# A mixture-of-experts combine with the slots on the partitions instead of the tokens

### What does this kernel compute?

```python
def moe(x, norm_g, norm_b, slot_g, slot_b, scale, slot_embeds, Wg, bg, Wu, bu, Wd, bd):
    x = _layernorm(x, norm_g, norm_b)                           # here (2, 2048, 128)
    se = _layernorm(slot_embeds, slot_g, slot_b) * scale        # (16, 64, 128): 1,024 slots
    logits = jnp.einsum('bnd,esd->bnes', x, se)
    dispatch = jax.nn.softmax(logits, axis=1)                   # over the tokens
    combine = jax.nn.softmax(logits.reshape(x.shape[0], x.shape[1], -1), axis=-1)   # over the slots
    slots = jnp.einsum('bnd,bnes->besd', x, dispatch)
    gate = jax.nn.gelu(jnp.einsum('besd,edf->besf', slots, Wg) + bg[None, :, None, :], approximate=False)
    up = jnp.einsum('besd,edf->besf', slots, Wu) + bu[None, :, None, :]
    eout = jnp.einsum('besf,efo->beso', gate * up, Wd) + bd[None, :, None, :]
    eout = eout.reshape(eout.shape[0], -1, eout.shape[-1])
    return jnp.einsum('bns,bso->bno', combine, eout)

x = x + ssm(_layernorm(x))
x = x + moe(_layernorm(x))
x = x + linear_attention(_layernorm(x))
x = x + moe(_layernorm(x))
return x
```

### Which lines change?

A step is now one block of 128 slots for a group (chunk) of 512 tokens, so there are 64 steps in each combine, written out without a loop. The logits come out with slots on partitions and tokens along the free dimension, and their exponentials are used as weights of the output product as they are: the transposes are gone. The maximum over the slots is taken in matmuls of its own (`max_logit`, tokens on partitions, high parts only), turned into a row by a matmul with an fp16 identity, and written to row 0 of `xT`, where the slot operand holds 16 (`UNIT`), so that the logit matmuls subtract it; what row 0 held before is added through the bias `c.sc` of the exponentials. ScalarE takes each exponential twice, once to fp16 and once to fp32; the low half is their difference, made by VectorE for even steps and by POOL for odd ones. A column of ones in `eo` gives the sum of the softmax, and the high parts' product with the low part of `eo` is added in PSUM, into the same columns. `finish` divides and adds to x on VectorE for two tiles at a time. Output is stored two tiles at a time. `c.sel` is dropped and `c.sc` made in its stead in the state space stage.

Lines taken out of the old combine stand in the kernel above and are left out here.

```diff
@@ -508,7 +508,7 @@
         def out_high(j, pj):
             act.wait_ge(self.out_transposed, j + 1)
-            nc.scalar.copy(self.eo[:, :, j, 0, :], self.OB[pj][:, :, :]).then_inc(self.out_hi, 1)
+            nc.scalar.copy(self.eo[:, :, j, DM:2 * DM], self.OB[pj][:, :, :]).then_inc(self.out_hi, 1)
         if self.exists(j, 1):
             gelu(j + 1, 1 - pj, 0)
@@ -556,7 +556,7 @@
         def out_low(j, pj):
             dve.wait_ge(self.out_hi, j + 1)
-            nc.vector.tensor_tensor(self.eo[:, :, j, 1, :], self.OB[pj][:, :, :], self.eo[:, :, j, 0, :], ALU.subtract)\
+            nc.vector.tensor_tensor(self.eo[:, :, j, 0:DM], self.OB[pj][:, :, :], self.eo[:, :, j, DM:2 * DM], ALU.subtract)\
                 .then_inc(self.out_lo, 1)
         if self.exists(j, 1):
@@ -604,6 +604,7 @@
         agg_ready, totals, inv_ready, spread, scaled_ready = (
             sem("agg_ready"), sem("totals"), sem("inv_ready"), sem("spread"), sem("scaled_ready"))
         slots_out, slots_hi, slots_low = sem("slots_out"), sem("slots_hi"), sem("slots_low")
+        ones_ready = sem("ones_ready")
         tokens = Tokens(nc, c, ctx, f"{name}_tok", xh, xT)
         experts = Experts(nc, c, ctx, f"{name}_exp", sT, eo, LB, MB, AG)
         block = ctx.enter_context(nc.Block(no_gpsimd_drain=True))
@@ -896,6 +897,7 @@
                     .then_inc(low_pool, 1)
             chain(pool, tokens.zero, nc.gpsimd.memset(tokens.xn[:, :, :, 0:1], UNIT), 1)
+            nc.gpsimd.memset(eo[:, :, :, 2 * DM:2 * DM + 1], 1.0).then_inc(ones_ready, 1)
             pool.wait_ge(tokens.rows.scales_ready, 1)
             for g in range(tokens.HALF):
                 tokens.normalise_on_gpsimd(tokens.HALF + g)
@@ -910,9 +912,13 @@
             for j in range(-1, SB + 1):
                 experts.on_gpsimd(pool, j)
             pool.wait_ge(experts.hid_lo, NE)
+            pool.wait_ge(ones_ready, 1)
 def moe_combine(nc, c, name, xT, eo, store):
@@ -920,155 +926,256 @@
         def sem(what):
             return nc.alloc_semaphore(f"{name}_{what}")
...
+        def sb(what, shape, dt=F32):
+            return ctx.enter_context(nc.sbuf_tensor(f"{name}_{what}", shape, dt))
+        def pb(what):
+            return ctx.enter_context(nc.psum_tensor(f"{name}_{what}", [P, 512], F32))
+        SUBS = 4
+        NC = BATCH * SEQ // (SUBS * P)
+        STEPS = NC * SB
+        UNITS = 2 * SUBS
+        LEAD, RING, BANKS, OBANKS = 2, 4, 3, 3
+        eh, el = sb("eh", [P, RING, 512], F16), sb("el", [P, RING, 512], F16)
+        e32 = sb("e32", [P, 2, 512])
+        mx, nmx = sb("mx", [P, SUBS, 2]), sb("nmx", [P, SUBS], F16)
+        id16 = sb("id16", [P, P], F16)
+        rs = sb("rs", [P, 2, 2, 1])
+        LB = [pb(f"L{i}") for i in range(BANKS)]
+        MB = [pb(f"M{i}") for i in range(2)]
+        OB = [pb(f"O{i}") for i in range(OBANKS)]
+        seC = c.seD[:, 0, :]
+        xf = c.x[:, :, :, :].rearrange("p b t d -> p (b t) d")
+        logits, exp_hi, exp_done = sem("logits"), sem("exp_hi"), sem("exp_done")
+        low_dve, low_pool, summed = sem("low_dve"), sem("low_pool"), sem("summed")
+        max_logits, maxed, peak_ready, turned, row_ready = (
+            sem("max_logits"), sem("maxed"), sem("peak_ready"), sem("turned"), sem("row_ready"))
+        pair_done, inverse_ready, x_ready, stored = sem("pair_done"), sem("inverse_ready"), sem("x_ready"), sem("stored")
+        unit_row, id16_ready = sem("unit_row"), sem("id16_ready")
         block = ctx.enter_context(nc.Block(no_gpsimd_drain=True))
...
+        def on_pool(n):
+            return n % 2 == 1
+        def count(which, n):
+            return sum(1 for m in range(n + 1) if on_pool(m) == which)
+        def wait_low(eng, n):
+            if on_pool(n):
+                eng.wait_ge(low_pool, count(True, n))
+            else:
+                eng.wait_ge(low_dve, count(False, n))
+        def wait_bank_read(eng, n):
+            if on_pool(n):
+                eng.wait_ge(exp_done, n + 1)
+            else:
+                eng.wait_ge(low_dve, count(False, n))
+        def tokens(ch):
+            return slice(ch * SUBS * P, (ch + 1) * SUBS * P)
+        def max_units(n):
+            return [(ch, u) for ch in range(1, NC) for u in range(UNITS)
+                    if n == max(SB * ch - 12 + u, u // 2 - LEAD)]
+        def turn_step(ch):
+            return SB * ch - 4
+        def pair_bank(ch, pair):
+            return OB[(2 * ch + pair) % OBANKS]
         @block.tensor
         def _(pe):
...
+            def max_logit(ch, u):
+                i, s, h = UNITS * ch + u, u // 2, u % 2
+                wait(pe, maxed, i - 1)
+                if u == 1:
+                    wait(pe, row_ready, ch)
+                tok = slice((ch * SUBS + s) * P, (ch * SUBS + s + 1) * P)
+                nc.tensor.matmul(MB[i % 2][:, :], xT[:, 0, tok], c.seh[:, h * 512:(h + 1) * 512],
+                                 start=True, stop=True).then_inc(max_logits, 1)
+            def keep_busy(times):
+                for _ in range(times):
+                    nc.tensor.matmul(OB[2][:, 0:2 * P], c.seh[:, 0:P], c.seh[:, 0:2 * P], start=True, stop=True)
+            def turn(ch):
+                pe.wait_ge(peak_ready, ch + 1)
+                for s in range(SUBS):
+                    last = nc.tensor.matmul(MB[1][0:1, s * P:(s + 1) * P], nmx[:, s:s + 1], id16[:, :],
+                                            start=True, stop=True)
+                last.then_inc(turned, 1)
+            def logit(n):
+                ch, k = n // SB, n % SB
+                bank = LB[n % BANKS]
+                if n >= BANKS:
+                    wait_bank_read(pe, n - BANKS)
+                if n == 0:
+                    pe.wait_ge(unit_row, 1)
+                if k == 0:
+                    pe.wait_ge(row_ready, ch + 1)
+                sl, tok = slice(k * P, (k + 1) * P), tokens(ch)
+                nc.tensor.matmul(bank[:, :], seC[:, sl], xT[:, 0, tok], start=True, stop=False)
+                nc.tensor.matmul(bank[:, :], c.selD[:, sl], xT[:, 0, tok], start=False, stop=False)
+                nc.tensor.matmul(bank[:, :], seC[:, sl], xT[:, 1, tok], start=False, stop=True).then_inc(logits, 1)
+            def collect(n):
+                ch, k = n // SB, n % SB
+                b, r = ch * BATCH // NC, n % RING
+                pe.wait_ge(exp_hi, n + 1)
+                for pair in range(2):
+                    bank = pair_bank(ch, pair)
+                    if k == 0:
+                        wait(pe, x_ready, 2 * ch + pair - OBANKS + 1)
+                    for q in range(2):
+                        tok = slice((2 * pair + q) * P, (2 * pair + q + 1) * P)
+                        out = bank[:, 2 * q * P:(2 * q + 1) * P + 1]
+                        nc.tensor.matmul(out, eh[:, r, tok], eo[:, b, k, DM:2 * DM + 1],
+                                         start=(k == 0 and q == 0), stop=False, skip_group_check=True)
+                        nc.tensor.matmul(out[:, 0:P], eh[:, r, tok], eo[:, b, k, 0:DM],
+                                         start=False, stop=False, skip_group_check=True)
+                    if pair == 0:
+                        wait_low(pe, n)
+                    for q in range(2):
+                        tok = slice((2 * pair + q) * P, (2 * pair + q + 1) * P)
+                        last = nc.tensor.matmul(bank[:, 2 * q * P:(2 * q + 1) * P + 1], el[:, r, tok],
+                                                eo[:, b, k, DM:2 * DM + 1], start=False,
+                                                stop=(k == SB - 1 and q == 1), skip_group_check=True)
+                    if pair == 0 and k == SB - 1:
+                        last.then_inc(pair_done, 1)
                 last.then_inc(summed, 1)
-            periods(pe, ((logit, 1), (transpose, 0), (collect, -1)), STEPS)
+            for u in range(UNITS):
+                max_logit(0, u)
+                keep_busy(2)
+            pe.wait_ge(id16_ready, 1)
+            turn(0)
+            keep_busy(4)
+            for n in range(-LEAD, STEPS):
+                if n >= 0 and n + LEAD < STEPS:
+                    logit(n + LEAD)
+                for ch, u in max_units(n):
+                    max_logit(ch, u)
+                if n < 0:
+                    logit(n + LEAD)
+                    continue
+                collect(n)
+                ch = n // SB + 1
+                if ch < NC and n == turn_step(ch):
+                    turn(ch)
         @block.vector
         def _(dve):
...
+            def peak(ch, u):
+                i, s, h = UNITS * ch + u, u // 2, u % 2
+                if u == 0:
+                    wait(dve, peak_ready, ch)
+                dve.wait_ge(max_logits, i + 1)
+                nc.vector.tensor_reduce(mx[:, s, h:h + 1], MB[i % 2][:, :], AX.X, ALU.max).then_inc(maxed, 1)
+                if u == UNITS - 1:
+                    dve.wait_ge(maxed, i + 1)
+                    wait(dve, turned, ch)
```

(129 more changed lines are left out.)

### What did one profiled run look like?

The page is one execution under the profiler, slowest core; times in us unless marked ns, Lnnn a source line. Parts: engine busy times, 40 slices in busy tenths (PEclk is TensorE's granted clock), DMA queues, the critical chain, the costliest instruction groups (busy, mean ns, idle before and its releaser), DMA issues. The chain is left out here.

```text
span 937.9 us, 19033 instructions
## 1 busy us (share of the span) xinstructions
PE 835.2 (89%) x5563; PEld 562.4 (60%) x5563; DVE 675.6 (72%) x1567; ACT 580.9 (62%) x1365; POOL 423.5 (45%) x388
## 2 busy tenths in 40 slices
PE   2659999997689999899998799998689999899998
PEld 1437877776334446667776466664334446667776
DVE  5747777776766653678888499999766663678886
ACT  2847666764267767767666555542367667667665
POOL 2148888886752222401111499997752212301111
PEclk9669999999799999999999799999799999999999
DMA  5010111110000000000000000000000000000000
GB/s 148 1 34 18 52 34 34 35 49 17 1 1 1 1 1 1 2 1 0 0 0 1 0 1 0 0 0 1 0 1 1 1 1 1 2 12 18 20 20 22
DMA packets 18794, 12.48 MB, mean 13 GB/s; under 512 B 3460, under 2 KB 18232, under 8 KB 18744
## 3 DMA queue, kind: packets, MB, share of 16 engines
q1 hardware_dynamic: 16040, 9.23, 3.5%
q0 software_dynamic: 544, 2.10, 0.8%
q10 hardware_dynamic: 2160, 0.53, 0.3%
HBM read 9.76 MB, written 2.10 MB: 13 GB/s over the span
## 5 line engine op out<-in xcount | busy, mean ns | idle before, releaser
L1025 POOL TENSOR_TENSOR x_res<-x_res,moe_comb_part 128x128 f32 (+1 forms) x64 | 29.2, 456 | 211.1 <-DVE x_res L1008 211.1
L895 POOL TENSOR_TENSOR moe_disp_el<-moe_disp_e,moe_disp_eh 128x512 f16<-128x512 f32 x42 | 48.5, 1155 | 152.4 <-ACT moe_disp_e L848 152.4
L777 DVE TENSOR_REDUCE moe_disp_mx<-moe_disp_M 128x1 f32<-128x512 f32 x128 | 83.1, 685 | 37.8 <-PE moe_disp_M L670 37.8
L1045 ACT CAST moe_comb_eh<-moe_comb_T 128x512 f16<-128x512 f32 x128 | 68.7, 589 | 65.1 <-PE moe_comb_T L963 65.1
L986 DVE TENSOR_REDUCE moe_comb_nmx<-moe_comb_L 128x1 f32<-128x1024 f32 x64 | 78.3, 1224 | 32.3 <-PE moe_comb_L L953 32.3
L845 ACT ACTIVATE moe_disp_eh<-moe_disp_L 128x512 f16<-128x512 f32 x128 | 76.4, 597 | 28.9 <-PE moe_disp_L L660 28.2
L972 PE MATMUL moe_comb_O<-moe_eo,moe_comb_eh 128*128 128x256 f16 x512 | 91.2, 273 | 0.0
L974 PE MATMUL moe_comb_O<-moe_eo,moe_comb_el 128*128 128x128 f16 x512 | 87.8, 219 | 0.0
L786 DVE TENSOR_TENSOR moe_disp_el<-moe_disp_L,moe_disp_eh 128x512 f16<-128x512 f32 x86 | 58.5, 684 | 38.6 <-ACT moe_disp_L L851 38.6
L993 DVE TENSOR_TENSOR moe_comb_el<-moe_comb_T,moe_comb_eh 128x512 f16<-128x512 f32 x128 | 82.4, 685 | 2.8 <-ACT moe_comb_eh L1045 2.7
L1765 PE MATMUL att_CUM<-att_kv,upto 128*128 128x360 f32 (+1 forms) x192 | 79.0, 507 | 1.4 <-DVE att_w L1878 0.6
(11 more groups left out here) (324 smaller groups left out, 2372.2 us busy)
## 6 DMA issues: line engine op xcount, KB each, us to landing
x_res<-in_x_dram POOLq DMA_DIRECT2D x2, 1024.0 KB, 11.8
ssm_ew<-in_Wg SPq DMA_DIRECT2D x16, 128.0 KB, 2.0
ssm_ew<-in_Wu SPq DMA_DIRECT2D x16, 128.0 KB, 2.1
ssm_ew<-in_Wd SPq DMA_DIRECT2D x16, 128.0 KB, 2.2
out<-x_res SPq DMA_DIRECT2D x32, 64.0 KB, 1.6
se_nat<-in_slot_embeds ACTq DMA_DIRECT2D x1, 512.0 KB, 5.6
wp_nat<-in_in_proj_w SPq DMA_DIRECT2D x1, 384.0 KB
wout_nat<-in_out_proj_w SPq DMA_DIRECT2D x1, 128.0 KB
```

The lines of the kernel that those rows point to most:

```text
L777: last = nc.vector.tensor_reduce(mx[:, j, c4:c4 + 1], MB[i % 2][:, :], AX.X, ALU.max).then_inc(maxed, 1)
L1045: nc.scalar.copy(eh[:, b, 4 * g:4 * g + 4, :], TB[g][:, :, :]).then_inc(hi_ready, 1)
```

### What were the times without the change?

| | |
|---|---|
| time, median of 3 runs | 942.2 us (940.88 to 942.61) |
| time of the profiled execution, its span | 939.93 us, 937.9 us |
| TensorE matmul busy | 835.2 us (89%) |
| TensorE weight load busy | 562.4 us (60%) |
| VectorE busy | 675.6 us (72%) |
| ScalarE busy | 580.9 us (62%) |
| POOL busy | 423.5 us (45%) |
| mean granted TensorE clock | 0.958 |

### What did the forecast say?

The prediction took TensorE to bound the combine: 22.5 us saved over 16 groups, less 4 us for slower starts and 1.5 us for stalls, gives 17 us less. It forecast 925 us, range 915 to 937.

### Faster or slower?

New time over old: 0.989, so faster.

| | before | after |
|---|---|---|
| time, median (lowest to highest) | 941.54 us (939.21 to 942.61), 4 runs | 930.72 us (929.88 to 932.16), 4 runs |
| span of the profiled execution | 937.9 us | 929.1 us |
| TensorE matmul busy | 835.2 us | 826.6 us |
| VectorE busy | 675.6 us | 639.9 us |
| ScalarE busy | 580.9 us | 598.8 us |

The kernel became faster: the ratio is 0.989, with a 95% interval of 0.9867 to 0.9913, or 10.8 us by the medians. The two profiled spans differ by 8.8 us.

A forecast was written before the change was run, and what follows sets the result against it.

The forecast's parts named there:

- That TensorE was the bound before: Old combine: TensorE sets the pace, each step of one 128-token tile starting 3.49 us after the last without a gap.
- That the output product costs little although it has half as many matmuls again: Combine's output product: 96 matmuls of 128 or 129 columns instead of 64, 0.056 us apart, 5.4 us per four tiles.
- That four tiles take 12.5 us: New combine on TensorE: four tiles, as eight steps with the turning, take 12.5 us, 1.4 us less than 13.96 us.
- the turning of the maxima into a row: Combine, once per group of four tiles: turning the maxima costs TensorE 0.2 us.
- the forecast of 17 us less: Whole kernel: net change of -17 us, from -22.5 + 4 + 1.5.
- multiplying one steady group by sixteen: Both combines: the gain of 1.4 us per four tiles, over 16 groups, gives 22.5 us.
- That the other engines stay below TensorE: Combine, per four tiles: others stay below 12.5 us, VectorE about 10.9 us, ScalarE 10.2 us; POOL has room.
- That each combine starts with some 2 us more idle: Start of each combine: eight maxima, turn and row precede the first logits, 2 us more idle, 4 us in all.
- That VectorE's queue stalls TensorE at the head of each group, 1.5 us in all: Group heads in the combine: VectorE has finish, low half and maximum together, some 1 us of stalls in some groups.
- That a latency of logits, two exponentials and low half might set the step, at 1.85 us and 957 us in all: Combine steps: unhidden chain makes 128 steps 1.85 us instead of 1.57, 957 us; strongest way to slower, slower's chance 0.08.

### Why the kernel became faster, and by less than forecast

**The main cause.** TensorE bounds the combine, and the change takes the fp32 transposes off it. With just as much transpose work put back on TensorE in the changed kernel, it took 983.7 us (one run) instead of 930.7. The change gives back about 42 to 44 of these 53 us elsewhere: the net is 10.8 us by the medians and 8.8 us by the spans. The traces before and after itemise it. In the running parts (from the first to the last output matmul of each combine) 480 of the 512 transposes stood, 0.109 us each: 52.5 us are gone. What is given back:

- the maxima's own matmuls, 102 of 128 of them in the running parts, 0.216 us each: 22.0 us;
- 18 more logit matmuls in the running parts, as fewer of them now stand ahead of the first output matmul: 3.9 us;
- the output product, 12 matmuls in each of 128 steps against 16 in each of 64 tiles, waits left out: 88.5 us instead of 85.7, 2.7 us;
- the turn of the maxima into a row: with it left out for 14 of 16 groups the running parts were 8.6 us shorter;
- the longer starts of the two combines, which hold the other 26 maxima: 4.5 us, net of the 32 transposes that stood there before;
- a wait of 0.85 us for POOL's last low half at the end of each combine: 1.7 us.

These sum to 43.4 us, which leaves 9.1 us where the spans differ by 8.8.

**That TensorE was the bound before** (steps of 3.49 us, no gaps): right. The busy times from the first to the last output matmul of the first combine, (columns: window, length, then busy us and count of TensorE, its weight loads, VectorE, ScalarE, POOL, then the granted clock, the share of DMA, GB/s), before and after:

```profile
405.10:511.80 106.70, 106.19 (x928) 83.49 (x926) 93.11 (x182) 74.32 (x153) 13.81 (x31) 1.00 0.00 0
```

```profile
407.90:507.90 100.00, 98.57 (x1031) 67.45 (x1029) 70.67 (x162) 84.56 (x132) 37.00 (x32) 1.00 0.01 2
```

TensorE is busy for 106.19 of 106.7 us, and then for 98.57 of 100.0, at the full granted clock (1.00, the level of 2.4 GHz) in both.

**That the output product costs little although it has half as many matmuls again:** right. The forecast took 0.056 us for a matmul of 128 columns with a new weight each from the experts' rows, and the new product's starts lie 0.057 us apart, with 128 and 129 columns. The Trainium skill, "TensorE: Matmul & The Clock Gate", section "Wait — 56ns, not 53.3ns?", states 55.6 ns from start to start for back-to-back matmuls of 128 columns at 2.4 GHz. The experts' rows agree (23 in 1.28 us, 55.7 ns each), and the new product lies 1 ns above.

**That four tiles take 12.5 us:** this is the step that failed, in one term, the turning of the maxima into a row. Measured were 13.05 us. Eight steps without a turn came to 12.37 us, as forecast (12.3); the forecast put the turning at 0.2 us, about what its four matmuls take to issue, and it cost 0.67 us. The first part is 0.40 us on TensorE: the four matmuls issue in 0.22 us, and the trace has a gap of 0.1 us ahead of them and one of 0.09 us behind. The second part is a wait of 0.26 us one step later: the next maximum matmul writes to the bank that holds the turned row, and ScalarE has not copied it yet. That ScalarE is busy with the exponentials is the smaller part of this wait. At the start of the combine, where it was idle, its copy began 0.42 us behind the first turning matmul, and in the running combine 0.52 us (454.09 to 454.61), so 0.1 us of the 0.26 can be put down to it and the rest to the chain from matmul to copy to matmul. The rows at the start:

```profile
403.53 0.38 PE L1009 MATMUL moe_comb_M<-moe_comb_id,moe_comb_nmx 128*1 128x128 f16 x4 [0.87 <-DVE moe_comb_nmx L1083]
403.95 0.59 ACT L1131 ACTIVATE moe_xT<-moe_comb_M 1x512 f16<-1x512 f32 x1 [7.75 <-PE moe_comb_M L1009]
```

Without the turn, groups of four tiles took 12.37 us and the kernel 923.8 us; with that one matmul moved behind the output product they took 12.79 us.

In all, the turns cost 8.6 us where the forecast had 16 times 0.2, or 3.2 us. That is 5.4 of the 8.2 us between the forecast of 17 us less and the 8.8 us in the spans. The rest is spread. The output product came 0.8 us above its forecast, the starts 0.4 us above, and the wait for POOL 0.2 us above the stalls that were forecast in its place. Some 1.3 us come from multiplying one steady group by sixteen: near the starts the mix of transposes, maxima and logits is another.

**That the other engines stay below TensorE:** right, but the sums from mean durations overstated VectorE. Its instructions of 0.69 us start 0.60 us apart when back to back (median of the maxima's reductions in the changed kernel). That every second low half goes to POOL is therefore no cause of the gain: with all of them on VectorE the kernel took 932.2 us (929.9 to 934.8) beside 930.7 (929.9 to 932.2), and TensorE was still 99% busy.

**That each combine starts with some 2 us more idle:** right in size, 2.6 and 1.8 us, and the rows agree with the reason given, eight maxima, turn and row ahead of the first logits: the first logit matmul comes 7.9 and 8.0 us behind the first matmul of the combine, where before it was itself the first. TensorE is not idle there, as the kernel gives it filler matmuls, but they do no work that counts.

**That VectorE's queue stalls TensorE at the head of each group, 1.5 us in all:** hardly any is there; the steps behind a group's head last 1.55 us, and only in the last group is one longer than its neighbours, by 0.08 us. A loss of that size stands elsewhere, at the end, where TensorE waits for POOL's last low half (with all low halves on VectorE it waits 0.47 us there, for VectorE). That its 1.7 us are close to the 1.5 us forecast for something else is luck:

```profile
507.46 0.29 PE L1046 MATMUL moe_comb_O<-moe_eo,moe_comb_el 128*128 128x129 f16 x2 [0.85 <-POOL moe_comb_el L1160]
```

**That a latency of logits, two exponentials and low half might set the step, at 1.85 us and 957 us in all:** it did not; two steps of lead hid it. Nor do 957 us come out of the forecast's own terms: 1.85 instead of 1.57 us in each of 128 steps is 35.8 us more, and on top of 925 us that is 961.

### What carries over to other kernels?

Where one engine has no gaps, count a restructuring in that engine's issue slots, and count all that comes in as well as what goes: here 52.5 us of transposes went and 43 us of other work, waits and longer starts came. Price a small block between two streams by its seams, too: four matmuls of 0.055 us cost 0.67 us, as they brought two gaps and a bank that stayed taken until another engine had read it. For an engine that seems near its limit, take the distance of back-to-back starts from the timeline, not the mean duration of a group.

### What did the hardware show?

The exponentials of the combine are slower than those of the dispatch, at the same shape. The rows of each, from the profile after the change (busy us, mean ns):

```profile
L1138 ACT ACTIVATE moe_comb_eh<-moe_comb_L,sc 128x512 f16<-128x512 f32 x128 | 87.9, 687 | 25.4 <-PE moe_comb_L L1025 23.8
L846 ACT ACTIVATE moe_disp_eh<-moe_disp_L 128x512 f16<-128x512 f32 x128 | 76.4, 597 | 28.9 <-PE moe_disp_L L661 28.2
```

The difference of 90 ns stands beside one of the code: in the combine the bias is a column of a tile (`c.sc`), in the dispatch there is none. The Trainium skill, "ScalarE: Activation LUTs", section "What ACT_TABLE_LOAD costs", states that each operand given as a column adds about 93 ns to an ACTIVATE; the difference of 90 ns in these two rows agrees. No run here took the bias away, so that it is the cause is argued from the rows and not shown. ScalarE was busy 84.6 of 100.0 us in the running combine, so it did not bound the steps, though the longer exponentials may have a part in the 0.1 us by which its copy of the row came later; no run separates that. The forecast had put ScalarE 1.2 us lower per group than its durations sum to.
